# Splitting a hidden layer input into rounded part and remainder after its transpose instead of before it

**Profile.** How to read it: one execution, slowest core, us unless ns; L and a number is a source line. 1 busy time by engine, 2 the same in 40 slices (tenths; PEclk the granted TensorE clock), 3 DMA queues, 4 the chain that set the end, 5 groups by cost and what they waited for, 6 DMA issues and landing times.

```text
span 2640.4 us, 43547 instructions
## 1 busy us (share of the span) xinstructions
PE 2559.6 (97%) x12112; PEld 2164.2 (82%) x12112; DVE 2096.0 (79%) x5885; ACT 276.7 (10%) x799; POOL 315.1 (12%) x265
## 2 busy tenths in 40 slices
PE   0999999999999999999998999999999999999999
PEld 0788888888888888888887888888888888888886
DVE  5677777777777777777778888888888888888884
ACT  4111111111111111111114100000000000000001
POOL 7322112221122211001005100000000000000000
PEclk9999999999999999999999999999999999999999
DMA  7000000000000000000005100000000000000000
GB/s 193 6 6 6 5 5 6 6 7 6 5 6 6 6 5 5 5 6 5 5 5 151 56 6 5 6 6 5 6 5 6 6 5 6 6 5 6 5 5 1
DMA packets 43578, 39.62 MB, mean 15 GB/s; under 512 B 7832, under 2 KB 42937, under 8 KB 43554
## 3 DMA queue, kind: packets, MB, share of 16 engines
q1 hardware_dynamic: 38561, 38.06, 5.2%
q0 software_dynamic: 4992, 1.29, 0.6%
HBM read 32.76 MB, written 6.56 MB: 15 GB/s over the span
## 4 chain that ended last, share of the span: by engine, by line
PE 96%; POOL 2%; DVE 1%; issue 1%; DMA 0%; ACT 0%; SPq 0%; DVEq 0%; ACTq 0%
PE y_ps L817 18%; PE y_ps L820 17%; PE y_ps L818 17%; PE y_ps L821 17%; PE y_ps L819 17%; PE z_ps L792 3%; PE hT_ps L772 2%; PE prodT_ps L772 2%; POOL area L417 2%; PE z_ps L793 1%; PE z_ps L794 1%; DVE w_st L322 0%; DVE acc L644 0%; PE prodT_ps L847 0%; PE y_ps L913 0%
## 5 line engine op out<-in xcount | busy, mean ns | idle before, releaser
L644 DVE SCALAR_TENSOR_TENSOR acc<-y_ps,x,acc 128x200 f32<-128x200 f32 x4736 | 1725.7, 419 | 420.4 <-PE y_ps L821 404.0
L817 PE MATMUL y_ps<-w_hi,hT 128*128 128x500 f32 (+1 forms) x2048 | 817.2, 399 | 7.9 <-DVE acc L644 7.1
L820 PE MATMUL y_ps<-w_st,hT 108*128 108x500 f32 (+1 forms) x2048 | 789.0, 385 | 0.0
L818 PE MATMUL y_ps<-w_hi,hT 128*128 128x500 f32 (+1 forms) x2048 | 786.5, 384 | 0.0
L819 PE MATMUL y_ps<-w_lo,hT 128*128 128x500 f32 (+1 forms) x2048 | 785.0, 383 | 0.0
L821 PE MATMUL y_ps<-w_st,hT 108*128 108x500 f32 (+1 forms) x2048 | 784.4, 383 | 0.0
L817 PEld LDWEIGHTS y_ps<-w_hi,hT 128*128 128x128 f32 x2048 | 385.2, 188 | 77.6 <-DVE acc L644 9.4
L821 PEld LDWEIGHTS y_ps<-w_st,hT 108*128 108x128 f32 x2048 | 390.0, 190 | 68.9
L819 PEld LDWEIGHTS y_ps<-w_lo,hT 128*128 128x128 f32 x2048 | 385.7, 188 | 72.1
L820 PEld LDWEIGHTS y_ps<-w_st,hT 108*128 108x128 f32 x2048 | 385.8, 188 | 69.9
L818 PEld LDWEIGHTS y_ps<-w_hi,hT 128*128 128x128 f32 x2048 | 390.7, 191 | 58.8
(11 more groups left out here) (80 smaller groups left out, 952.4 us busy)
## 6 DMA issues: line engine op xcount, KB each, us to landing
area<-w_dram SPq DMA_DIRECT2D x38, 225.0 KB
area<-w_dram SPq DMA_DIRECT2D x38, 200.0 KB
z_between_phases<-z_out SPq DMA_DIRECT2D x64, 100.0 KB, 1.7
z_in<-z_between_phases SPq DMA_DIRECT2D x64, 100.0 KB, 2.0
area<-w_dram SPq DMA_DIRECT2D x40, 112.5 KB
area<-tbl_dram,ids_sb POOLq DMA_INDIRECT x156, 2.4
area<-wt_dram SPq DMA_DIRECT2D x1, 1024.0 KB
area<-w_a_dram SPq DMA_DIRECT2D x1, 600.0 KB
```

Source lines behind the costliest of these rows:

```text
L644: nc.vector.scalar_tensor_tensor(out=to, in0=part, scalar=scale, in1=to if f else bias[:, layer, :], op0=ALU.mult, op1=ALU.add).then_inc(s ...
L817: nc.tensor.matmul(y, hT[:, u, 0, :], w_hi[:, cols], start=True, stop=False)
L818: nc.tensor.matmul(y, hT[:, u, 1, :], w_hi[:, cols], start=False, stop=False)
L820: nc.tensor.matmul(y, hT[0:RS, u, 2, :], w_st[0:RS, 0, cols], start=False, stop=False)
```

**Starting point.**

| | before |
|---|---|
| time, median of 3 (lowest to highest) | 2644.54 us (2643.01 to 2646.89) |
| span of the profiled execution | 2640.4 us |
| TensorE matmul busy | 2559.6 us (97%) |
| VectorE busy | 2096.0 us (79%) |
| ScalarE busy | 276.7 us (10%) |
| TensorE's share of the chain of waits that ended last | 96% |
| TensorE's idle time ahead of the step matmuls, for VectorE's adds | 7.1 us in 5 waits |
| granted TensorE clock, 160 to 2580 us | 0.99 to 1.00 |

**Task.**

```python
# x0, h: [b, field, d];  W0: [200, 39, 39], W1 and W2: [200, 39, 200]
for W, b in ((W0, b0), (W1, b1), (W2, b2)):
    z = jnp.einsum('bfd,bgd,ofg->bod', x0, h, W) + b[None, :, None]
    h = jax.nn.relu(z)
    xs.append(h)
z = jnp.sum(jnp.concatenate(xs, axis=1), axis=2)      # summed over d
# then concat with dense_ctx, 616 -> 512 -> 256 -> 1 with relu between
```

**Patch.** ScalarE writes only the exact relu output to `hs`, in four pieces (128 columns plus the stacked 108 = 36 + 72 and its twin). TensorE transposes three blocks instead of four. ScalarE then rounds from PSUM into `hT`, in three instructions, with a 0/1 scale per partition that blanks the part of block 3 which is to hold remainders. VectorE subtracts the rounded values from PSUM in two instructions and writes the remainders straight into `hT`; this comes after half unit 13 of the step, where before VectorE made the remainder from `hs` after half unit 10 (layer 1) or 3 (layer 2). In layer 1 the transposes go ahead of half unit 13 instead of 14. A step's first matmul waits for `hT_lo` and `hT_hi`.

```diff
-            def hidden_hi(z, n):
+            def hidden_relu(z, n):
                 wait(act, hT_done, n)
-                nc.scalar.activation(hs[:, 0:O], z, ACT.Relu).then_inc(hs_hi, 1)
-                twice = hs[:].rearrange("p (a n) -> p a n", a=2)[:, :, O:O + GH]
-                nc.scalar.activation(twice, z[:, GA:O].rearrange("p (a n) -> p a n", a=2), ACT.Relu).then_inc(hs_hi, 1)
-
-            def hidden_T(n, u):
+                nc.scalar.activation(hs[:, 0:O], z, ACT.Relu).then_inc(hs_done, 1)
+                nc.scalar.activation(hs[:, O:O + GH], z[:, GA:GA + GH], ACT.Relu).then_inc(hs_done, 1)
+                nc.scalar.activation(hs[:, GA + RS:GA + RS + GB], z[:, GA:O], ACT.Relu).then_inc(hs_done, 1)
+                nc.scalar.activation(hs[:, GA + RS + GB:SCOL], z[:, GA + GH:O], ACT.Relu).then_inc(hs_done, 1)
+
+            def hidden_hi(n, u):
                 act.wait_ge(hT_done, n + 1)
                 wait(act, y_done, hT_free(n))
-                nc.scalar.activation(hT[:, u, 0:2, :], hT_ps[:, 0:2, :], ACT.Copy).then_inc(hT_ready, 1)
-                nc.scalar.activation(hT[0:RS, u, 2:4, :], hT_ps[0:RS, 2:4, :], ACT.Copy).then_inc(hT_ready, 1)
+                nc.scalar.activation(hT[:, u, 0, :], hT_ps[:, 0, :], ACT.Copy).then_inc(hT_hi, 1)
+                nc.scalar.activation(hT[0:RS, u, 3, :], hT_ps[0:RS, 2, :], ACT.Copy,
+                                     scale=is_lo_h[0:RS, :]).then_inc(hT_hi, 1)
+                nc.scalar.activation(hT[0:RS, u, 2, :], hT_ps[0:RS, 1, :], ACT.Copy).then_inc(hT_hi, 1)
...
-            def hidden_lo(z, n):
-                dve.wait_ge(hs_hi, 2 * n + 1)
-                nc.vector.scalar_tensor_tensor(out=hs[:, O + GH:2 * O + GH], in0=z, scalar=0.0,
-                                               in1=hs[:, 0:O].bitcast(f32), op0=ALU.max,
-                                               op1=ALU.subtract).then_inc(hs_lo, 1)
+            def hidden_lo(n, u):
+                dve.wait_ge(hT_hi, 3 * n + 3)
+                nc.vector.tensor_tensor(hT[:, u, 1, :], hT_ps[:, 0, :], hT[:, u, 0, :].bitcast(f32),
+                                        ALU.subtract).then_inc(hT_lo, 1)
+                nc.vector.tensor_tensor(hT[0:RS, u, 3, :], hT_ps[0:RS, 2, :], hT[0:RS, u, 3, :].bitcast(f32),
+                                        ALU.subtract).then_inc(hT_lo, 1)
...
                     if q == 10:
-                        hidden0_lo(c + 1)
+                        sum0(c + 1)
                     if q == 12:
 
                         dve.wait_ge(prod_ready, c + 1)
                         take_x0(c + 1, 1 - u)
+                    if q == 13:
+                        hidden_lo(c + 1, 1 - u)
...
-                    if q == 3:
-                        hidden2_lo(c + 1, 1 - u)
+                    if q == 13:
+                        hidden_lo(n + 1, 1 - u)
...
             def hidden_T(n):
-                pe.wait_ge(hs_hi, 2 * n + 2)
-                pe.wait_ge(hs_lo, n + 1)
-                wait(pe, hT_ready, 2 * n)
-                src = hs[:].bitcast(f32)
-                low = GA + RS
-                transpose(hT_ps[:, 0, :], src[:, 0:GA])
-                transpose(hT_ps[:, 1, :], src[:, low:low + GA])
-                transpose(hT_ps[0:RS, 2, :], src[:, GA:low])
-                transpose(hT_ps[0:RS, 3, :], src[:, low + GA:low + low]).then_inc(hT_done, 1)
+                pe.wait_ge(hs_done, 4 * n + 4)
+                wait(pe, hT_hi, 3 * n)
+                wait(pe, hT_lo, 2 * n)
+                transpose(hT_ps[:, 0, :], hs[:, 0:GA])
+                transpose(hT_ps[0:RS, 2, :], hs[:, GA + RS:SCOL])
+                transpose(hT_ps[0:RS, 1, :], hs[:, GA:GA + RS]).then_inc(hT_done, 1)
...
-                pe.wait_ge(hT_ready, 2 * c + 2)
+                pe.wait_ge(hT_lo, 2 * c + 2)
+                pe.wait_ge(hT_hi, 3 * c + 3)
                 for q in range(NY):
                     if q == 4:
                         prod_T(c + 1, 1 - u)
                     if q == 9:
                         layer0(c + 1)
-                    if q == 14:
+                    if q == 13:
                         hidden_T(c + 1)
```

More of the change, by code:

```diff
@@ L51 @@
 NY = 2 * NU
-SCOL = 2 * (GA + RS)
+SCOL = GA + 2 * RS
 TOP_IN = 3 * O + 16
@@ L163, in dlrm_tower @@
         top_x = sb("top_x", [P, NBLK, TOP_IN])
-        hs = sb("hs", [P, SCOL], f32r)
+        hs = sb("hs", [P, SCOL])
         hT = sb("hT", [P, 2, 4, P], f32r)
@@ L176, in dlrm_tower @@
         is_rest_lo = sb("is_rest_lo", [P, 1])
+        is_lo_h = sb("is_lo_h", [P, 1])
         bt1_sb = sb("bt1_sb", [P, 4])
@@ L223, in dlrm_tower @@
         z0_biased = sem("z0_biased")
-        hs_hi = sem("hs_hi")
-        hs_lo = sem("hs_lo")
+        hs_done = sem("hs_done")
         hT_done = sem("hT_done")
-        hT_ready = sem("hT_ready")
+        hT_hi = sem("hT_hi")
+        hT_lo = sem("hT_lo")
         y_done = sem("y_done")
@@ L365, in load_z1 @@
             def load_z1(c, u):
-                wait(sp, hs_hi, 2 * (NCH + c - 1))
-                wait(sp, hs_lo, NCH + c - 1)
+                wait(sp, hs_done, 4 * (NCH + c - 1))
                 sp.dma_start(z1_in[:, u, :], z1_dram[c, :, :]).then_inc(z1_loaded[u], 16)
@@ L407, in _ @@
             nc.gpsimd.memset(is_rest_lo[:], 0.0).then_inc(blank, 1)
-            pool.wait_ge(blank, 3)
+            nc.gpsimd.memset(is_lo_h[:], 1.0).then_inc(blank, 1)
+            pool.wait_ge(blank, 4)
             nc.gpsimd.affine_select(out=ident[:], in_=ident[:], compare_op=ALU.not_equal, fill=1.0, base=0,
@@ L414, in _ @@
                                     base=2 * NREST - 1, pattern=[[0, 1]], channel_multiplier=-1).then_inc(consts, 1)
+            nc.gpsimd.affine_select(out=is_lo_h[:], in_=is_lo_h[:], compare_op=ALU.is_ge, fill=0.0,
+                                    base=GB - 1, pattern=[[0, 1]], channel_multiplier=-1).then_inc(consts, 1)
             def gather(b, f):
@@ L454, in _ @@
         def _(act):
-            act.wait_ge(consts, 3)
+            act.wait_ge(consts, 4)
             act.wait_ge(w0_sum, 2)
@@ L500, in prepare1, with hidden2_relu @@
                 act.wait_ge(z0_biased, c + 1)
-                hidden_hi(z0_sb[:], c)
-                hidden_T(c, u)
-            def hidden2_hi(c, u):
+                hidden_relu(z0_sb[:], c)
+                hidden_hi(c, u)
+            def hidden2_relu(c, u):
                 act.wait_ge(z1_loaded[u], z1_count(c, u))
-                hidden_hi(z1_in[:, u, :], NCH + c)
+                hidden_relu(z1_in[:, u, :], NCH + c)
             def prepare2(c, u):
-                hidden2_hi(c, u)
-                hidden_T(NCH + c, u)
+                hidden2_relu(c, u)
+                hidden_hi(NCH + c, u)
             def z1_count(c, u):
@@ L521, in _ @@
             prepare1(NCH - 1, 1)
-            hidden2_hi(0, 0)
+            hidden2_relu(0, 0)
             round_weights(1, range(0, 5))
-            hidden2_hi(1, 1)
+            hidden2_relu(1, 1)
             round_weights(1, range(5, 8))
-            hidden_T(NCH, 0)
+            hidden_hi(NCH, 0)
             round_weights(1, range(8, 13))
-            hidden_T(NCH + 1, 1)
+            hidden_hi(NCH + 1, 1)
             round_weights(1, range(13, NG))
@@ L581, in z0_bias @@
                 dve.wait_ge(z0_done, c + 1)
-                wait(dve, hs_hi, 2 * c)
-                wait(dve, hs_lo, c)
+                wait(dve, hs_done, 4 * c)
                 wait(dve, sums0, c)
@@ L600, in add_to_sums, with sum0 @@
                                                op1=ALU.add).then_inc(s, 1)
-            def hidden0_lo(c):
+            def sum0(c):
                 dve.wait_ge(z0_biased, c + 1)
-                hidden_lo(z0_sb[:], c)
                 add_to_sums(z0_sb[:], 0, c, sums0, c)
-            def hidden2_lo(c, u):
-                dve.wait_ge(z1_loaded[u], z1_count(c, u))
-                hidden_lo(z1_in[:, u, :], NCH + c)
             def take_x0(n, u):
@@ L729, in _ @@
             z0_bias(0)
-            hidden0_lo(0)
+            sum0(0)
+            hidden_lo(0, 0)
             step1(0, 0)
@@ L741, in between_closing @@
                 if q == 5:
-                    hidden0_lo(NCH - 1)
+                    sum0(NCH - 1)
                 if q == 6:
                     take_x0(NCH - 1, 1)
[L745 to L748, removed]
+                if q == 7:
+                    hidden_lo(NCH - 1, 1)
                 if q == 24:
                     take_x0(NCH, 0)
+                if q == 26:
+                    hidden_lo(NCH, 0)
             def between_opening(q):
@@ L754, in between_opening @@
                     take_x0(NCH + 1, 1)
-                if q == 15:
-                    hidden2_lo(2, 0)
+                if q == 2:
+                    hidden_lo(NCH + 1, 1)
                 if q == 27:
                     take_x0(NCH + 2, 0)
+                if q == 29:
+                    hidden_lo(NCH + 2, 0)
             rest_lo_part(NCH - 1, 1)
@@ L853, in step2 @@
```

(9 more changed lines are left out.)

**Outcome.** The edit cost 0.65% of the run time.

| | before | after |
|---|---|---|
| median (lowest to highest, 4 runs each) | 2643.78 us (2641.2 to 2646.89) | 2661.31 us (2659.72 to 2662.99) |
| span of the profiled execution | 2640.4 us | 2658.6 us |
| TensorE matmuls | 12112 | 11984 |
| granted TensorE clock, whole span | 0.999 | 0.998 |
| a step of layer 1, mean of 56 | 21.22 us | 21.345 us |

The ratio after to before is 1.0065, 95% interval 1.0051 to 1.0079: the kernel became 17.5 us slower with 128 transposes less. The step times are worked out from the timeline of TensorE, from the transposes of one step to those of the next. About 60 steps of each layer explain the whole: 60 x 0.125 + 60 x 0.17 = 17.7 us.

A forecast was written before the change was run, and what follows sets the result against it. TensorE was taken to bound both layers. A 0.11 us gain and a stand of about 0.1 nearly cancel: 128 x -0.01 = -1.3 us, so 2643 us, 8 times in 10 between 2632 and 2655.

The forecast's parts named there:

- What bounds the kernel: In both layers TensorE is the bound, 97% busy; VectorE follows it with idle time to spare.
- The gain: TensorE's transposes in each of 128 steps: one less saves 0.11 us, 14 us in all, all on the path.
- When the remainders are there: End of a layer 2 step: VectorE's two subtractions end at 2009.79; the next step's weight load would start at 2009.68.
- What TensorE stands at the boundary: Between steps: 0.05 to 0.1 us for the signal plus an unhidden weight load, estimated as 0.1 us standing each time.
- Layer 1 alike, and the relu pieces in time: Layer 1 comes out like layer 2; extra ScalarE pieces fit into idle time, barely ahead of layer 1's transposes.
- The way to slower: Later PSUM reads by subtractions, or fourth relu piece delaying layer 1's transposes: 0.1 us more a step, about 2655 us.

**Why the prediction was wrong.**

The main cause of the slowdown: the remainders of the next step's input now end 0.13 us after TensorE could have begun to load that step's first weights, and in TensorE's queue the late wait was followed by two satisfied ones, each 0.08 to 0.10 us long, so that the load started another 0.22 to 0.23 us later and was hidden by nothing. TensorE lost 0.28 us at each of 120 boundaries, 34 us in all, and gained 0.11 us a step by the missing transpose (14 us), with another 0.05 us a step in layer 1 (3 us). With the same subtractions one half unit earlier the kernel took 2628.0 us, 33.3 less; with the same lateness but the late wait last of the three it took 2641.9 us; as changed it takes 2661.3 us.

- **What bounds the kernel.** The prediction said TensorE, with VectorE following at leisure. Right: only what stood in TensorE's stream moved the time.
- **The gain.** Four transposes in 0.60 us and one alone in 0.272 gave 0.11 us for each transpose, 14 us in all. Right: the stretch from the first transpose to the next step matmul fell from 0.36 to 0.25 us, and in layer 2 the step without late data was 0.11 us shorter than before. The kernel with the subtractions one half unit earlier was 15.8 us faster than before, of which 1.8 are not in that sum: its layer 1 steps are 0.16 us shorter, not 0.11. In its trace 0.02 of the other 0.05 us lie ahead of layer 0's matmuls and 0.03 behind them, spread over many matmuls that follow each other a few ns closer; why they do stays open.
- **When the remainders are there.** From the end of half unit 13, three adds at 0.335 us and two subtractions of an estimated 0.27 us it was forecast that they end 0.11 us after the weight load's slot. Measured 0.13 us, with subtractions of 0.28 (median over the boundaries 0.14). Right.
- **What TensorE stands at the boundary.** This step failed: the prediction took "some 0.05 to 0.1 for the signal" and an exposed weight load, and from them "0.1 us at each boundary". The signal is worth 0.05 to 0.06 us and the exposed load 0.10. With the late wait last of the three the stand is indeed 0.11 us (0.19 - 0.18 ahead of the first matmul and 0.33 - 0.23 ahead of the second), and the time 2641.9 us, where 2643 was forecast. But in the changed kernel two satisfied waits stood behind the late one and added 0.17 us a step, so the stand was 0.28. 0.17 us x 120 boundaries is 20 us, and 19.4 us is what the order of the waits alone gave back. The diff showed the order (`hT_lo`, then `hT_hi`, then the bank's wait in `unit_half`); the prediction gave it no price.
- **Layer 1 alike, and the relu pieces in time.** Right. The gap at the boundary is 0.37 us there and 0.36 in layer 2, and the four relu pieces ended before the transposes' slot: in the trace after the last of them ends at 714.73 us and the transposes' weight load starts at 715.07, with no idle time.
- **The way to slower.** It was put as 0.1 us more a step, 2655 us, from later PSUM reads or the fourth relu piece. Neither occurred; the size was too small and the mechanism another.

The Trainium skill, in the page "Perfetto Trace Analysis", section "Identifying Dependency Chains", says that an instruction which waits on several engines may have separate semaphore instructions put ahead of it for the further conditions. The traces agree in that waits stand on instructions of their own ahead of the weight load, two at each of 120 boundaries of the changed kernel; but there they are register instructions that work out a wait's count, and a semaphore instruction stands among them only in the run with a third wait behind, at 60 boundaries. The two start at medians of 0.04 and 0.13 us after the late data, the load at 0.22 to 0.23, so they run one after another once the late wait lets go. In the list of waits this shows as "issue" 120 times, and as "DVE hT" 119 times where the late wait is the last one. The Trainium skill's page "TensorE: Matmul & The Clock Gate", section "LDWEIGHTS (loading the stationary operand)", gives P / 1.2 ns for a load of P columns, 107 ns for 128 by an estimate from that formula. The record of such a load lasts 0.19 us here, and as a duration that is the one to use; but two loads with nothing between them start 0.11 us apart (2023.04 and 2023.15), and a boundary with a late load has 0.10 us more between the first and the second matmul (0.33 against 0.23), which agrees with the formula.

**What to carry to other kernels.**

When a change moves a producer close to the moment at which the busiest engine needs its data, price the hand-over in full: the end of the data against the slot of the weight load (not of the matmul), the signal, the load that is no longer hidden, and every further wait that stands behind the late one on the engine's queue. Inside the loops of this kernel, writing the wait that is satisfied last directly at the instruction and the others ahead of it did that; it alone was worth 19.4 us of 2661. The compiled program can order waits otherwise than the source, as it did here outside the loops, so read it in the trace. Better still, find the producer a place with slack, which here was one half unit earlier and worth 33.3 us.

**What the runs showed of the hardware.**

- A satisfied wait on TensorE costs nothing measurable while the stream runs ahead (one more in the kernel before: ratio 0.9998, 0.9989 to 1.0008), and 0.07 to 0.10 us when it stands behind a late one on the queue. In the loops such a wait is an instruction of its own; where counts were constants, the same source order gave a load 0.05 us after the data, with nothing between.
- From VectorE's end to TensorE's weight load the way is 0.05 to 0.06 us when the late wait is the last.
- Where such a loss repeats, the trace puts it down to "issue" on the row of weight loads. With three waits behind the late one it named VectorE's adds at 60 of the 120 boundaries and "issue" at the others, though the adds that the bank's wait asks for, those of half unit 12 of the step that ends, come ahead of the subtractions in VectorE's list and were done. Who was late did not change; the name changed with what stood behind the late wait.
